# Register waits of a graph network kernel: on the waiting instruction, or on a semaphore increment ahead of it

**Profiler page.** The page is one execution under the profiler, slowest core; times in us unless marked ns, Lnnn a source line. Parts: engine busy times, 40 slices in busy tenths (PEclk is TensorE's granted clock), DMA queues, the critical chain, the costliest instruction groups (busy, mean ns, idle before and its releaser), DMA issues. The chain is left out here.

```text
span 14556.0 us, 229228 instructions
## 1 busy us (share of the span) xinstructions
PE 6194.2 (43%) x41742; PEld 4831.3 (33%) x41743; DVE 4412.4 (30%) x18474; ACT 3916.7 (27%) x13496; POOL 9189.0 (63%) x8348
## 2 busy tenths in 40 slices
PE   4444444444555555552333333333333333333333
PEld 2222222223444444442333333233333333333333
DVE  4444444445444444443111111211111111111111
ACT  3444444443333333321111111111121111111111
POOL 5555555556888888884666666566666656666665
DMA  4333333334455554541111111111111111111111
GB/s 116 100 102 102 99 97 96 96 94 63 61 62 61 61 62 61 62 59 42 16 16 16 16 16 16 20 16 16 16 16 16 16 21 16 16 16 16 16 16 21
DMA packets 805020, 671.18 MB, mean 46 GB/s; under 512 B 417876, under 2 KB 663828, under 8 KB 802727
## 3 DMA queue, kind: packets, MB, share of 16 engines
q0 software_dynamic: 452736, 234.14, 14.8%
q1 hardware_dynamic: 349659, 430.53, 11.2%
q10 hardware_dynamic: 2588, 6.12, 0.1%
HBM read 562.94 MB, written 107.13 MB: 46 GB/s over the span
## 5 line engine op out<-in xcount | busy, mean ns | idle before, releaser
L736 POOL DMA_INDIRECT table<-table,idx x4992 | 4838.7, 969 | 3149.9 <-ACT idx L743 1638.0
L816 PE MATMUL psum_acc<-table 128*128 128x48 f32 (+1 forms) x12288 | 2946.7, 417 | 5074.1 <-DVE acc L778 2363.5
L816 PEld LDWEIGHTS psum_acc<-table 128*128 128x128 f32 x12288 | 2733.0, 328 | 5287.7 <-issue 5244.2
L1097 POOL DMA_INDIRECT sums<-rows,idx x1664 | 2619.5, 1574 | 577.6 <-issue 430.9
L504 POOL DMA_INDIRECT rows<-table,idx x1668 | 1670.2, 1001 | 1581.9 <-ACT idx L556 1059.2
L789 DVE TENSOR_TENSOR table<-iota,dstf 128x512 f32 x1536 | 1064.6, 693 | 3059.2 <-issue 2074.7
L743 ACT CAST idx<-srow 128x4 int32 (+1 forms) x1266 | 243.2, 193 | 6322.7 <-DVEq L797 4262.1
L778 DVE TENSOR_TENSOR acc<-acc,psum_acc x1539 | 311.3, 202 | 3420.0 <-remote 2352.8
L704 PE MATMUL psum_acc<-parts,onehot 128*128 128x48 bf16 x6144 | 338.8, 215 | 1600.5 <-DVE onehot L647 1433.7
L1013 PE MATMUL psum_exp<-table,onet 128*128 x6144 | 432.3, 219 | 1376.2 <-DVE onet L932 1166.2
L756 ACT ACTIVATE table<-table,w 128x48 f32<-128x48 f32 x3328 | 840.6, 323 | 26.2 <-DMA table<-table,idx 12.4
(11 more groups left out here) (183 smaller groups left out, 7162.2 us busy)
## 6 DMA issues: line engine op xcount, KB each, us to landing
drow<-rows_dram SPq DMA_DIRECT2D x832, 128.0 KB
lrow<-in_logit_rows SPq DMA_DIRECT2D x416, 256.0 KB
table<-table,idx POOLq DMA_INDIRECT x4992
srcrow<-rows_dram SPq DMA_DIRECT2D x416, 128.0 KB
hid_dram<-hid SPq DMA_DIRECT2D x416, 96.0 KB
hid<-hid_dram SPq DMA_DIRECT2D x416, 96.0 KB
rows<-table,idx POOLq DMA_INDIRECT x1668
sums<-rows,idx POOLq DMA_INDIRECT x1664
```

The source lines that it names most:

```text
L736: pool.indirect_dma_start(out=ring[:, u, 0:cols], out_offset=None, in_=src_table, in_offset=bass.IndirectOffsetOnAxis(ap=idx[:, u:u + 1], ...
L816: last = nc.tensor.matmul(psum_acc[:, ds(win & 1, 1), 0:cols].rearrange("p r c -> p (r c)"), hot[:, j % 2, u, :], ring[:, j * G + u, 0:col ...
L1097: pool.indirect_dma_start(out=sums[c], out_offset=bass.IndirectOffsetOnAxis(ap=idx[:, slot:slot + 1], axis=0), in_=rows[:, slot, 0:CS], in ...
```

**Starting point.**

| quantity | value |
|---|---|
| median of 3 runs | 14595.77 us (14580.96 to 14623.55) |
| span of the profiled execution | 14556.0 us |
| instructions | 229228 |
| POOL busy | 9189.0 us (63%) |
| PE busy | 6194.2 us (43%) |
| DVE busy | 4412.4 us (30%) |
| ACT busy | 3916.7 us (27%) |
| gathers of the light passes (L736) | 4992, 969 ns each |
| scatters of the message pass (L1097) | 1664, 1574 ns each |
| gathers of the first pass (L504) | 1668, 1001 ns each |

**Task.**

```python
h = relu(layernorm(x))
x = x + segment_sum(h[src] * edge_weight[:, None], dst)              # layer 0
# layer 1: per edge a two-layer MLP of edge_attr plus an adaptive logit gives a gate
msg = (silu(edge_attr @ W1.T + b1) @ W2.T + b2 + adapt) * h[dst] * (cw * node_mult[dst])[:, None]
agg = segment_sum(msg, src) / segment_sum(node_mult[dst], src)
x = x + layernorm(h + agg) * gamma + beta
# layer 2: edge softmax by destination
a = exp(logit - segment_max(logit, dst)[dst]); a = a / segment_sum(a, dst)[dst]
x = x + elu(segment_sum(h[src] * a[:, None], dst))
# layer 3: two rounds of the sum of layer 0, averaged with their input
```

**Modification.** At 26 of the 42 places the line with the increment of `s_seen` goes, and the wait stands on the instruction behind it. The 16 others keep theirs. Nothing else changes. The diff, cut to the passes' main loops:

```diff
 first pass, scalar engine
                     def weigh(i, j):
                         act.wait_ge(s_rows[j % RING], i * (GB // RING * 16 * G) + (j // RING + 1) * 16 * G)
-                        act.sem_inc(s_seen, 1)
                         for u in range(G):
...
                             with act.Fori(*spans[j]) as k:
                                 win = act.snap(wn_act)
                                 act.wait_ge(s_maxed, win)
-                                act.sem_inc(s_seen, 1)
                                 nc.scalar.activation(pen[:, :], drow[:, j % 2, :], ACT.Abs, scale=BIG, bias=far[:, ds(k, 1)]).then_inc(s_pen, 1)
...
 light pass, scalar engine
                             act.wait_ge(s_done, i * GB + (j + 1))
-                            act.sem_inc(s_seen, 1)
                             stage((j + LEAD) % DEPTH, i * U + (j + LEAD) * G)
                             act.wait_ge(s_landed_rows[j], i * (16 * G) + (arrived + 16 * G))
-                            act.sem_inc(s_seen, 1)
                             for u in range(G):
...
 light pass, vector engine
                                 dve.wait_ge(s_picked, dve.snap(room_dve))
-                                dve.sem_inc(s_seen, 1)
                                 nv.tensor_tensor(hot[:, j % 2, :, :],
...
 light pass, tensor engine
                                 pe.wait_ge(s_kept, win)
-                                pe.sem_inc(s_seen, 1)
                                 pe.wait_ge(s_spread, win)
...
```

More of the change, by code:

```diff
@@ L521, in store_hidden @@
                         sp.wait_ge(s_hid, g + 3)
-                        sp.sem_inc(s_seen, 1)
                         sp.dma_start(hid_dram[:, ds(g * GW, GW)], hid[0:C, par, :]).then_inc(s_hidout[par], 16)
```

**Effect.** The edit saved 0.7% of the run time.

The kernel after the change took 14513.07 us as the median of 4 runs (14500.73 to 14519.53), the one before 14600.16 us (14580.96 to 14623.55). The ratio is 0.993, with a 95% interval of 0.991 to 0.995: 87 us faster, a third of the 260 us that were forecast.

What follows compares the result with a forecast made beforehand. The DVE, ACT, PE loop was taken to pace the light passes, a three-engine chain the first pass, GpSimd the message pass. Gains of 120 and 140 us sum to 260, from 14,596 to 14,335 us, range 13,850 to 14,620.

Steps and rivals of the forecast that it cites:

- The message pass gives nothing, since GpSimd sets its pace: Message pass: GpSimd is busy with scatters for 1843 of 2200 us and none of its waits changes, so no gain expected.
- 120 us from the first pass: First pass: about four increments per group on a chain through three engines, 416 x 4 x 0.07 = 120 us gained.
- 140 us from the light passes: Light passes: 1248 groups, about two increments each on the chain, 175 us, partly hidden by GpSimd's queue depth, so 140 us.
- The price per increment: Each removed semaphore increment was estimated at 0.07 us, a quarter of the 0.3 us gap; no profile row prices one.
- two of the four per group lie on the chain: Light passes: about two increments per group were taken to lie on the chain, 175 us over 1248 groups before hiding.
- About 15,000 increments go: Whole kernel: about 15,000 executed semaphore increments, 6.5% of 229,228 instructions, would go from ACT, DVE, PE and SP.
- A sequencer can compute addresses ahead of the semaphore: Sequencers could run past a wait to compute addresses; remote and issue stalls may shrink, a larger gain given no size.
- The way to the other side, a wait against a register that costs more on the instruction itself: Carried register waits cost 0.05 us over 0.03 saved, half of 15,000 on the chain: near 14,750 us; slower, chance 0.15.

**Why the prediction was wrong in size and right in direction.**

The change made the kernel 87 us faster, by 0.7%, and the main cause is ScalarE's two increments per group in the light passes. With only those two taken out the kernel was 0.5% faster (ratio 0.9949, 0.9932 to 0.9965), and with the four places of the light passes alone it was 0.6% faster (0.994), 87 us. The index copy for which GpSimd starves stands behind one of the two. Against a forecast of 14,335 us the measured 14,513 us lies within the range, but the gain is a third of the forecast of 260 us.

- **The message pass gives nothing, since GpSimd sets its pace.** Right: 3124.6 us before, 3126.1 us after.
- **120 us from the first pass.** This is the step that failed outright. With only its eleven places changed the ratio was 1.0005 (0.9996 to 1.0015): at most 6 us of gain. I read the wait of GpSimd for ScalarE and of PE for DVE as a chain of short steps from which four increments per group could be taken. 4,562 instructions do go, eleven per group, and nothing surfaces: ScalarE's sequencer had 21 us of slow instructions where the same pass unchanged had 181 us, while VectorE's addition waited 1062 us for remote releases where it had waited 852 us. What holds these releases back is not known.
- **140 us from the light passes.** Right in mechanism, too large: 87 us. The loop of DVE, ScalarE and PE does set the pace, and less starving is what shows it (GpSimd's wait for the index copy fell from 1365 to 1222 us). The price per increment was not too high for its own engine. From its start to the next instruction's start, at the median, an increment took 75 ns on ScalarE and 96 ns on VectorE, and the one on TensorE became a plain wait, 106 ns for 151. Over the three light passes that is 187 + 147 + 69 = 403 us, of which 87 us surfaced, a fifth. The estimate that two of the four per group lie on the chain took the loop for one that runs at these prices throughout. It doesn't: VectorE's sequencer spent 1370 us in register and semaphore instructions that took about 0.7 us each, and for 2004 us more VectorE, ScalarE and TensorE all stood still for over 2 us at a time, together 3374 us of 7884 us. After the change these were 554 and 2833 us, 3387 us. The slow instructions went and quiet time took their place, but not by a fixed exchange: with the light passes untouched and only the first pass changed the sum was 3157 us. So the price of an increment cannot be read off the usual lengths of its neighbours. A small slip lies beside it: 1401 gathers of 1351 us with 0.3 us behind each come to 1771 us of the 2200, not 1740, which still leaves a fifth.
- **About 15,000 increments go.** 12,111 instructions did. At places where two waits stand in a row one of them keeps an instruction of its own, with or without the increment; TensorE still executes 1,536 of them in the light passes:

```profile
L799 PEldq EVENT_SEMAPHORE  x1536: 51/51/51, 6685.6 to 14492.4; - x192
```

  The Trainium skill says in Perfetto Trace Analysis, under Identifying Dependency Chains, that instructions which wait for several engines may have EventSemaphore instructions put ahead of them; this line agrees: it holds the wait for VectorE's one-hot, and the wait for VectorE's addition stands on the register instruction behind it. It is not so everywhere: at TensorE's two waits ahead of the second layer, in the message pass, 834 increments stood before the change, and 9 such instructions remained.
- **A sequencer can compute addresses ahead of the semaphore.** Wrong. Where an address depends on the loop, the wait now stands on the register instruction that computes it: in the light passes 1007 of the gaps of over 0.5 us on ScalarE's sequencer end at the register instruction of the index copy, 6116 us in all, where 1187 such gaps ended at the increment ahead of it, 6067 us. So only the increment's own time is saved.
- **The way to the other side, a wait against a register that costs more on the instruction itself.** Not borne out for the change as a whole. Yet one place does hurt: with only VectorE's increment of the light passes taken out the kernel was some 50 us slower (ratio 1.0033, 1.0021 to 1.0044).

What I had not reckoned with is that one engine's sequencer can cost the others time. With 16 increments per group on the otherwise idle SyncE, in nobody's chain, the kernel after the change went from 0.993 to 1.0059 of the time before; with an empty loop there instead, to 1.0252, part of which is SyncE finishing its loop after each pass (the gaps between passes grew by 198 us, the passes themselves by 237 us). So increments as well as adds and branches on an engine in nobody's chain lengthen the passes; that SyncE's added wait for the count of finished groups has a part in it was not tested. In the one case where instructions were doubled in the chain, 5,568 more cost 51 us, 9 ns each, and the 21,500 more on SyncE cost about 190 us, also 9 ns each. At this rate the 12,111 removed ones would be worth 110 us and the first pass's 4,562 some 40 us; but the first pass gave none. Nor does it hold for each engine in the light passes: ScalarE's 2,496 gave 67 to 75 us, 27 to 30 ns each, and VectorE's 1,536 made the kernel slower. That two cases agree on 9 ns is not enough to price with. Shown is that instructions of 0.7 us occur on SyncE, ScalarE and VectorE, and that gaps of VectorE cluster in steps of about that length; that they move between the engines is read from the traces. What they come from stays open; whether recording the profile has a part in them was not tested either, since every figure on them comes from a profiled execution. Open is also whether the loss with VectorE's increment gone is a cost of its own or only a matter of how the engines fall in step: with that one increment put back in the changed kernel the ratio was 0.9915 (0.9898 to 0.9932), which overlaps the whole change's.

One candidate can be set aside. The Trainium skill says in Runtime: NRT & Kernel Launch, under Instruction fetch mechanics, that a taken branch to a target outside the loaded window waits for its code to be fetched. In the kernel before, the instruction queues moved 26 and 11 packets in all (the lines give packets, MB and share), none of them between 9391 and 11926 us, while VectorE has 508 slow instructions there (359 us), and there are 145 quiet stretches (702 us):

```profile
q14 instruction: 26, 0.21, 0.0%
q8 instruction: 11, 0.18, 0.0%
```

The stalls are not fetches of code that the trace shows.

**What to carry to other kernels.**

An increment or a register instruction between engines is cheap by its own row (75 to 151 ns from start to start here), and in this case only a part of that surfaced, 87 of 403 us in the light passes and nothing in the first pass. Take the sum of the removed instructions as an upper bound, and find by single edits which engine's count: here two on ScalarE gave nearly all. Before it is priced, look at how long the same instruction takes at its longest: where the view by source line shows a median of 17 to 111 ns and a maximum of 1.4 us, usual lengths leave out a part of the stage. Idle work on an unused engine was not free either. Where waits stand in a row, count what remains in the new trace: TensorE kept an instruction for each of 1,536 first waits in the light passes, and for 9 of 834 at another place.

**What the runs showed of the hardware.**

- Single register, branch and semaphore instructions take 17 to 111 ns at the median and at times 0.7 us, or twice that. The line is of VectorE's instructions that compute the address of the one-hot, kernel before, light passes:

```profile
L789 DVEq FUSED_REGOPS  x1536: 4/111/1396, 6652.6 to 14541.4; - x192
```

- How many of them there are changes with what the other engines execute: VectorE has 1930 in the light passes before, 780 after, 1484 with only ScalarE's increments gone; an added loop of SyncE has 4733, at 0.72 us each. They do not simply come where a sequencer has most to do: in the message pass before, VectorE's executes 8495 instructions in 3125 us, more per us than in the light passes (19,941 in 7884 us), and has none.
- An increment by TensorE can reach VectorE long after the modelled end of its matmuls: 9.6 and 11.3 us in the stretch shown. In the light passes before, 636 of VectorE's 1536 additions start over 5 us after the end of the matmuls they wait for; the median is 1.2 us.
- The length of GpSimd's gathers was not touched by them: 944 to 947 ns at the median in every run.
